# All ten sorted groups of a head in one pass, a finer split of the values, and another sharing of head 7's dense output products

## The diff under test

In heads 1 to 7 the ten sorted groups of the head before are all multiplied in the first pass; the second pass has none. The forty expert numbers are loaded by two calls in a row ahead of the turns. The second half of a second pass's context rows is turned during the next pass's projections. Stage buffers in the attention tile are taken from its last tile downwards, with a semaphore for each. The values are split in four pieces (tiles 0 to 3, 4 and 5, 6, 7) instead of three (0 to 3, 4 to 6, 7), and the second piece is split before the turns. GpSimd's gathers take another order. Head 7's output weights of its own are rounded during the scores instead of the turns. Of head 7's dense products ScalarE scales two experts a tile instead of three, VectorE adds six instead of five, and GpSimd adds two sums instead of three. The diff is given cut to its core (left out: names of semaphores, renamed waits, and the places where the pieces are renumbered):

```diff
...
@@ -634,15 +633,15 @@
         ctx_lo0 = sb(dense, "ctx_lo0", [P, S], F32R)
         ctx_lo1 = sb(dense, "ctx_lo1", [P, S], F32R)
         ctx_hi1 = sb(dense, "ctx_hi1", [P, S], F32R)
-        part_o = sb(dense, "part_o", [P, RING, PARTS, D])
+        part_o = sb(dense, "part_o", [P, RING, CHAINS, D])
         last_hi = [ctx_hi0, ctx_hi1]
         last_lo = [ctx_lo0, ctx_lo1]
         dense.close()
-        sb(sh, "kept", [P, max(3 * S + (LOADS + 2 * SPLITS) * BANK, 4 * S + RING * PARTS * D)])
-
-
-        BEGUN = [[(0, 0), (1, 1)], [(0, 2)]]
-        ADDED = [[(2, 0), (3, 1)], [(2, 0), (3, 1), (1, 2)]]
+        sb(sh, "kept", [P, max(3 * S + (LOADS + 2 * SPLITS) * BANK, 4 * S + RING * CHAINS * D)])
+
+
+        OUT_BEGUN = [(0, 0), (1, 1)]
+        OUT_ADDED = [[(2, 0), (3, 1)], [(0, 0), (1, 1), (2, 0), (3, 1)]]
 
 
         VALUE_ADDED = [(4, 0), (5, 1), (6, 0), (7, 1), (2, 0), (3, 1)]
...
@@ -711,7 +709,7 @@
 
         ADDS = E - CHAINS
         LATE_VALUES = {u: [u - 1] for u in range(1, ADDS + 1)}
-        PIECES = [slice(0, GT), slice(GT, TB - 1), slice(TB - 1, TB)]
+        PIECES = [slice(0, GT), slice(GT, TB - 2), slice(TB - 2, TB - 1), slice(TB - 1, TB)]
         VP = len(PIECES)
...
@@ -736,8 +734,11 @@
 
             return bank_of(turn, 0) if k == 2 else bank_of(pair[1], k)
 
-        def rows_bank(g):
-            return bank_of(pair[0], 0) if g == 0 else bank_of(turn, 1)
+        def rows_bank(h, b, g):
+
+            if g == 0:
+                return bank_of(pair[0], 0)
+            return bank_of(turn, 1) if groups(h, b) else bank_of(ctxp, 0)
 
         def mix_banks(k):
...
@@ -748,24 +749,23 @@
 
         def groups(h, b):
 
-            if h == 0:
-                return []
-            if h == H - 1:
-                return [(SH - 1) * NGS + k for k in range(NGS)] if b == 0 else []
-            return [(h - 1) * NGS + b * NGB2 + k for k in range(NGB2)]
+            return [(h - 1) * NGS + k for k in range(NGS)] if h > 0 and b == 0 else []
+
+        def rows_follow(h, b):
+
+            return 0 <= h < SH and not groups(h, b)
 
         def groups_before(h, b):
 
             return sum(len(groups(i, j)) for i in range(H) for j in range(B) if (i, j) < (h, b))
 
-        def stored_before(h, b):
-
-            done = [G % NGS for i in range(H) for j in range(B) if (i, j) < (h, b) for G in groups(i, j)]
-            return 16 * sum(k < NGB2 for k in done), 16 * sum(k >= NGB2 for k in done)
+        def stores_of(slot_used, heads_done):
+
+            per_head = sum(stage_of(k) == slot_used for k in range(NGS))
+            return 16 * per_head * heads_done
 
         def stage_of(G):
-            head, k = divmod(G, NGS)
-            return k % (TB if head == SH - 1 else NGB2)
+            return TB - 1 - G % NGS % TB
 
         EARLY = {9: 0, 12: 1}
         ROUND_FROM = 4
...
@@ -867,11 +867,11 @@
                         row = acc[:, n, :]
 
                         pool.wait_ge(out_done, 2 * n + 2)
-                        for j in range(PARTS):
+                        for j in range(CHAINS):
                             if j > 0:
-                                pool.wait_ge(acc_chain, n * (PARTS - 1) + j)
+                                pool.wait_ge(acc_chain, n * (CHAINS - 1) + j)
                             ins = nc.gpsimd.tensor_tensor(row, row, part_o[:, n % RING, j, :], ALU.add)
-                            if j < PARTS - 1:
+                            if j < CHAINS - 1:
                                 ins.then_inc(acc_chain, 1)
                             else:
                                 ins.then_inc(out_merged, 1)
...
@@ -913,23 +913,20 @@
                     nc.gpsimd.tensor_tensor(flat(wqk_lo), flat(wqk), f32(flat(wqk_hi)), ALU.subtract).then_inc(qk_split, 1)
 
                 for h in range(H):
-                    for b in range(B):
-                        if (h, b) == (H - 1, 1):
-                            break
-                        if (h, b) > (0, 0):
-                            scatter(*((h, 0) if b == 1 else (h - 1, 1)))
+                    if h > 0:
+                        scatter(h - 1, 1)
                         if h > 1:
-                            gather(h - 2, b, 0)
-                        if b == 1:
-                            split_next(h)
-                        elif h > 0:
-                            split_o_lo(h - 1)
-                        if (h, b) == (H - 1, 0):
                             gather(h - 2, 1, 0)
-                            gather(h - 2, 0, 1)
+                        split_o_lo(h - 1)
+                        if h > 1:
                             gather(h - 2, 1, 1)
-                        elif h > 1:
-                            gather(h - 2, b, 1)
+                    if h < H - 1:
+                        scatter(h, 0)
+                        if h > 0:
+                            gather(h - 1, 0, 0)
+                        split_next(h)
+                        if h > 0:
+                            gather(h - 1, 0, 1)
                 gather(H - 2, 0, 0)
                 gather(H - 2, 1, 0)
                 split_o_lo(H - 1)
...
@@ -952,7 +949,9 @@
                             need(pe, turn_done, p * TURNS)
                         elif i == 1:
 
-                            need(pe, rows_done, 4 * min(p, B * SH))
+                            need(pe, rows_done, 4 * min(p, B * SH) - (2 if rows_follow(*divmod(p - 1, B)) else 0))
+                        elif i == 2 and rows_follow(*divmod(p - 1, B)):
+                            rows_turn(*divmod(p - 1, B), 1)
                         m = 0
                         for k in range(DC):
                             for wt, yt in ((wqk_hi, yT_hi), (wqk_hi, yT_lo), (wqk_lo, yT_hi)):
...
@@ -1142,7 +1142,7 @@
                         for kind, t in interleaved:
                             {"values": values, "scores": scores}[kind](h, b, t)
                         if mine:
-                            experts = experts_of(mine[:NGB2])
+                            experts = experts_of(mine[:NGB2]) + experts_of(mine[NGB2:])
                         for u in range(TU + LAG):
                             if u < TU:
                                 turn_attn(h, b, u)
...
@@ -1158,15 +1158,11 @@
                             if u >= LAG:
                                 context(h, b, u - LAG)
                         for k, G in enumerate(mine):
-                            if k == NGB2:
-                                experts = experts_of(mine[NGB2:])
                             mix(h, b, k, G, experts)
                             if k + 2 < len(mine):
                                 sort_turn(mine[k + 2])
                             if k == 0 and h < SH:
                                 rows_turn(h, b, 1)
-                        if not mine and h < SH:
-                            rows_turn(h, b, 1)
                 for i in range(1, 2 * NT):
                     output(i)
...
@@ -1243,30 +1236,26 @@
                 def sort_split(G):
                     act.wait_ge(sort_ready, G + 1)
                     need(act, mix_ready, 2 * (G - SPLITS + 1))
-                    k = G % NGS % NGB2 if G // NGS < SH - 1 else G % NGS
+                    k = G % NGS
                     nc.scalar.activation(sortT_hi[:, G % SPLITS, :], sort_bank(k), ACT.Copy).then_inc(sort_hi, 1)
 
                 def mixed(k, G):
-                    if stage_of(G) < k:
-
-                        act.wait_ge(stored_low, 16 * NGB2 * (G // NGS + 1))
+                    if k >= TB:
+
+                        act.wait_ge(staged_out[stage_of(G)], stores_of(stage_of(G), G // NGS) + 16)
                     act.wait_ge(mix_ready, 2 * G + 1)
                     nc.scalar.activation(attn[:, stage_of(G), 0:BANK], mix_banks(k)[0], ACT.Copy).then_inc(mix_low, 1)
 
-                def output(i):
-
-                    n, half = divmod(i, 2)
+                def output(n):
+
                     b, t = divmod(n, TB)
-                    if i == 0:
+                    if n == 0:
 
                         act.wait_ge(norm_step, 2 * B * H)
-                    if half == 0:
-
-                        need(act, out_merged, n - RING + 1)
-                    act.wait_ge(out_ready, i + 1)
-                    for q, j in BEGUN[half]:
-                        e = half * EH + q
-                        nc.scalar.activation(part_o[:, n % RING, j, :], last_banks(i)[:, q * D:(q + 1) * D],
+                    need(act, out_merged, n - RING + 1)
+                    act.wait_ge(out_ready, 2 * n + 1)
+                    for e, j in OUT_BEGUN:
+                        nc.scalar.activation(part_o[:, n % RING, j, :], last_banks(2 * n)[:, e * D:(e + 1) * D],
                                              ACT.Copy, scale=gate_on[:, b, t, e:e + 1]).then_inc(out_scaled, 1)
 
                 for h in range(H):
...
@@ -1281,6 +1270,10 @@
                             exps(h, b, t)
                             if t == GT - 1:
```

(75 more changed lines are left out.)

## What the kernel has to compute

```python
def _L0_ffn_ref(x, q_w, k_w, v_w, o_w, sel_v_w, sel_o_w, route_scale):
    gate_v = _get_sel_gate(x, sel_v_w, rs)
    gate_o = _get_sel_gate(x, sel_o_w, rs)
    q = jnp.einsum('bsd,hpd->bhsp', x, q_w.reshape(H, P, D))
    k = jnp.einsum('bsd,hpd->bhsp', x, k_w.reshape(H, P, D))
    xv = jnp.einsum('bsd,hedp->bshep', x, v_w.reshape(H, E, D, P))
    v = jnp.einsum('bshep,bshe->bhsp', xv, gate_v)
    att = jax.nn.softmax(jnp.einsum('bhqp,bhkp->bhqk', q, k) * SCALE, axis=-1)
    ctx = jnp.einsum('bhqk,bhkp->bqhp', att, v)
    weighted = ctx[:, :, :, None, :] * gate_o[..., None]
    out = jnp.einsum('bshep,hepd->bsd', weighted, o_w.reshape(H, E, P, D))
    return out
...
x = x + _L0_ffn_ref(_L0_cond_ref(x, ...), ...)
x = x + _L1_ffn_ref(_L1_cond_ref(x, ...), ...)
```

## Baseline

| | before |
| --- | --- |
| median of 3 runs | 1422.19 us (1420.12 to 1423.38) |
| profiled execution, its time | 1422.2 us |
| its span | 1420.4 us |
| granted TensorE clock, mean | 0.958 |
| busy PE / PEld | 1308.7 us (92%) / 1090.3 us (77%) |
| busy DVE | 985.7 us (69%) |
| busy ACT | 673.7 us (47%) |
| busy POOL | 754.8 us (53%) |

### Its profile

The page is one execution under the profiler, slowest core; times in us unless marked ns, Lnnn a source line. Parts: engine busy times, 40 slices in busy tenths (PEclk is TensorE's granted clock), DMA queues, the critical chain, the costliest instruction groups (busy, mean ns, idle before and its releaser), DMA issues. The chain is left out here.

```text
span 1420.4 us, 19787 instructions
## 1 busy us (share of the span) xinstructions
PE 1308.7 (92%) x6922; PEld 1090.3 (77%) x6922; DVE 985.7 (69%) x1981; ACT 673.7 (47%) x1321; POOL 754.8 (53%) x631
## 2 busy tenths in 40 slices
PE   8159999999999999999999999999999999658898
PEld 7138787888888888888888787878888887556788
DVE  4967676767676777777676767676868577469852
ACT  4004363636363646454554545454646445235542
POOL 3400414223666667576857675767476878843300
PEclk9569999999999999999999999999999999877989
DMA  6132011221554456354726372637264953220000
GB/s 180 53 107 78 31 38 52 78 94 61 148 126 105 104 135 169 62 137 101 189 42 172 67 195 36 179 61 199 38 169 88 268 77 60 30 71 1 16 15 31
DMA packets 166373, 137.14 MB, mean 97 GB/s; under 512 B 12644, under 2 KB 161412, under 8 KB 166276
## 3 DMA queue, kind: packets, MB, share of 16 engines
q1 hardware_dynamic: 126852, 91.81, 20.9%
q0 software_dynamic: 39424, 44.07, 17.6%
HBM read 74.98 MB, written 60.82 MB: 96 GB/s over the span
## 5 line engine op out<-in xcount | busy, mean ns | idle before, releaser
L901 POOL DMA_INDIRECT acc<-out_sorted,slot x224 | 346.1, 1545 | 66.2 <-issue 64.1
L1341 DVE SCALAR_TENSOR_TENSOR part_v<-pair,gates_v,part_v 128x128 f32<-128x128 f32 x768 | 216.8, 343 | 140.9 <-ACT part_v L1191 140.9
L887 POOL DMA_INDIRECT ctx_sorted<-rows,slot x224 | 217.6, 971 | 153.1 <-DVE rows L1403 87.5
L1367 DVE TENSOR_TENSOR attnT_lo<-turn,attnT_hi 128x512 fp32r<-128x512 f32 x256 | 174.9, 688 | 64.0 <-ACT attnT_hi L1215 61.9
L1191 ACT ACTIVATE part_v<-pair,gates_v 128x128 f32<-128x128 f32 x256 | 81.7, 364 | 280.8 <-PE pair L980 280.8
L1215 ACT ACTIVATE attnT_hi<-turn 128x512 fp32r<-128x512 f32 x256 | 151.3, 598 | 77.4 <-PE turn L1023 72.9
L980 PE MATMUL pair<-wv_lo,yT_hi 128*128 128x512 f32 x512 | 162.5, 399 | 0.0
L980 PE MATMUL pair<-wv_hi,yT_hi 128*128 128x512 f32 x512 | 162.1, 398 | 0.0
L980 PE MATMUL pair<-wv_hi,yT_lo 128*128 128x512 f32 x512 | 161.1, 396 | 0.0
L1023 PEld LDWEIGHTS turn<-ident,attn 128*128 128x128 f32 x1024 | 125.5, 140 | 34.8 <-DVE attnT_lo L1367 5.2
L1023 PE MATMUL turn<-ident,attn 128*128 128x128 f32 x1024 | 151.5, 273 | 0.0
(11 more groups left out here) (287 smaller groups left out, 2935.0 us busy)
## 6 DMA issues: line engine op xcount, KB each, us to landing
out_sorted<-attn SPq DMA_DIRECT2D x70, 512.0 KB, 5.2
sorted_ctx<-ctx_sorted SPq DMA_DIRECT2D x70, 256.0 KB, 4.3
raw<-in_L_ffn_v_w_dram SPq DMA_DIRECT2D x16, 512.0 KB, 5.4
raw<-in_L_ffn_o_w_dram SPq DMA_DIRECT2D x8, 1024.0 KB, 9.7
ctx_sorted<-zeros SPq DMA_DIRECT2D x2, 2560.0 KB, 13.0
ctx_sorted<-rows,slot POOLq DMA_INDIRECT x224
acc<-out_sorted,slot POOLq DMA_INDIRECT x224, 3.9
acc<-in_x_dram SPq DMA_DIRECT2D x4, 512.0 KB, 5.3
```

The lines of the kernel that those rows point to most:

```text
L887: nc.gpsimd.indirect_dma_start(out=ctx_sorted[h % 2], out_offset=bass.IndirectOffsetOnAxis(ap=slot[:, s, h, b * TB + t:b * TB + t + 1], ax ...
L901: nc.gpsimd.indirect_dma_start(out=acc[:, n, :], out_offset=None, in_=out_sorted[h % 2], in_offset=bass.IndirectOffsetOnAxis(ap=slot[:, s, ...
L1341: ins = nc.vector.scalar_tensor_tensor(out=part_v[:, n % RING, j, :], in0=value_banks(t)[:, e * P:(e + 1) * P], scalar=gates_v[:, n, h, e: ...
L1367: nc.vector.tensor_tensor(attnT_lo[:, u % PT, :], bank_of(turn, n), f32(attnT_hi[:, u % PT, :]), ALU.subtract).then_inc(turn_done, 1)
```

## On the chip

The edit cost 0.61% of the run time.

| | before | changed |
| --- | --- | --- |
| median | 1421.72 us (1420.12 to 1423.38, 6 executions) | 1429.97 us (1425.59 to 1436.50, 6 executions) |
| ratio | | 1.0061, 95% interval 1.0047 to 1.0075 |
| profiled execution, its span | 1420.4 us | 1434.8 us |
| granted TensorE clock, mean | 0.958 | 0.957 |

The change makes the kernel slower by 0.61%. The changed kernel's executions also lie 11 us apart, where those of before lie 3 us apart, and the profiled one is the slowest of them.

The account below looks back on a forecast made before the run. The prediction took TensorE to bound the kernel and summed its gaps: -11 - 5 - 1 + 28 + 6 = +17 us. It forecast slower, 1438 us, range 1416 to 1454 us, with chance 0.72 for slower.

Parts of the forecast that it names:

- Forty numbers at once: Ahead of the turns in heads 1 to 7: 8.2 us of loads against a 4.2 us lead, +28 us, plus +6 us clock.
- The strongest way to the other side: Ahead of the turns, the sequencer's lead hides forty loads too, only the gaps count: 1405 us; faster by over 0.2% given 0.20.
- The finer value split: Before the context products: tiles 4 and 5 ready earlier, fifteen waits for the values' low half nearly all removed, -11 us.
- The second load of numbers in head 7: Between head 7's groups: its 3.2 us without issue and an estimated 1.6 us of slower products go, -5 us.
- The dense products: At the dense products: the 11.3 us wait set by GpSimd's eight gathers stays, two sums instead of three give -1 us.
- Ten groups in one pass fit, as head 7 ran ten already: In the first passes of heads 1 to 7: ten sorted groups in one pass fit, no cost counted.

## Looking back

### Why the direction was right and the reasons were wrong

The prediction was slower, 1438 us in a range of 1416 to 1454. Measured were 1429.97 us against 1421.72 us, a ratio of 1.0061 (1.0047 to 1.0075). The direction was right by luck: the term that made it, 34 us for forty expert numbers loaded at once, was worth nothing, and two costs that the sum did not have took its place. (The sum itself, +17 us on 1422.2, gives 1439 us.)

**The main cause: the loads of the sorted groups land late beside the stores of the results.** With all ten groups of a head in one pass, TensorE takes a group every 1.8 to 1.9 us, and each 256 KB load of a group is issued behind a 512 KB store of another's result, while the DMA engines' mean share is 1.00 (315 GB/s, in the window that holds head 2's groups). TensorE waited 10.2 us for those loads in the profiled execution. With the stores alone issued four groups later, so that all ten follow the last load, the changed kernel took 1410.49 us, 19.5 us less than the change and 12 us less than the kernel before in the same series (ratio 0.9913, 0.9879 to 0.9946), and those waits were gone. The cleaner measure is 10.4 us: with the long splits of heads 1 to 6 already taken out (the second cause, below), the same move of the stores brought 1422.54 to 1412.11 us. SyncE itself was not late: in head 2 of the change it issued the last load 0.3 us after its buffer came free, but the group could be turned only 6.9 us after that issue, and 5.0 us after it with the stores behind. Whether the loads land late because the stores stand ahead of them on the queue or because both share the DMA engines was not taken apart; with the weight split moved and the stores later too, the share was 1.03 for 4 us inside the groups and TensorE did not wait, which speaks against the share alone. Pass by pass, with the 4.1 us of each long split taken off, the first passes of heads 1 to 6 take 0.7 to 2.9 us less with the later stores alone and head 7's 1.7 us less, 14.1 us together.

**The second cause.** In these traces VectorE's operations with both inputs in SBUF are held off while GpSimd splits weights in SBUF. A value split of 0.28 us took 3.92 us in three heads of the changed kernel's profiled execution, as long as GpSimd's run of three weight splits, and each time the pass took 4.1 us more. In the kernel before GpSimd had been idle for 9.5 to 17.6 us when these weights became ready (read in heads 2 to 4); with the finer split added to that kernel, VectorE was held 1.15 us. In the changed kernel a gather ends at that moment. In the three long cases, and in the one with the later stores, it ends just as VectorE's split starts; in the short ones that have a gather just ahead it ends 0.3 us earlier. Why that makes the difference is open. With the weight split moved ahead of the gathers, so that GpSimd waits for its weights there, the kernel took 1422.54 us, 7.4 us less than the change, with no long split in heads 1 to 6. With the gathers left where they are and GpSimd waiting for VectorE, the same value split took 0.28 us, even where a gather ended just as it started, so it is the overlap with the weight splits that counts and not the gathers alone. That run took 1434.93 us all the same, as TensorE's waits for sorted groups grew from 10.2 to 25.7 us. The Trainium skill, page "SBUF — State Buffer", section "SBUF: two separate sides", says that VectorE and GpSimd share a pair of ports under an exclusive lock, which a VectorE operation with two SBUF inputs needs too against a GpSimd operation that reads SBUF, and that the loser blocks for the other's whole instruction. The trace agrees on the block, but here it lasted for a run of three instructions (3.92 us), and in head 7, in the kernel with both the weight split moved and the stores later, for one of four (a merge of 4.65 us).

**Forty numbers at once, predicted +28 us and +6 us for the clock: wrong, 0 us.** The step that failed is the length of the loads. The prediction set a lead of 4.2 us against 8.2 us for forty numbers, twice the 4.1 us that twenty cost between two groups of head 7. The lead was about right: the loads start 4.1 us ahead of the first transpose (32.53 and 36.65 us into the pass). But ahead of the turns the two instructions, twenty numbers each, took 2.9 to 3.1 us together, and the same profile of the kernel before that gave the prediction its 4.1 us shows twenty numbers in 1.36 to 1.54 us there and in 3.90 us between the groups. Why the place matters so much is open. In the changed kernel the first transpose follows the scores with no idle time, and it comes at the same 36.65 us as in a pass that loads no numbers. The strongest way to the other side, that the lead hides them, was what happened. A lead bound by the queue would be longer than this: the Trainium skill, page "Advanced Engine Details and Errata", section "Engine Queue Depths", gives TensorE a queue of 64. By it, 32 pairs of weight load and product at the 0.235 us of the scores make 7.5 us, an estimate from that figure. No run here shows a lead of that length.

**The finer value split, predicted -11 us: mis-sized, about -4 us in the trace.** Alone it gave 1419.32 us (ratio 0.9977, 0.9962 to 0.9991). The fifteen waits of 0.73 us went, but the remaining small split stands where GpSimd's weight split starts: VectorE is held 1.15 us instead of 0.28, the next turned piece is late, and TensorE waits 0.39 us there. A pass gained 0.24 us. With GpSimd made to wait, the group products start another 0.83 us earlier (59.22 instead of 60.05 us into the pass), which is the part that the hold took back.

**The second load of numbers in head 7, predicted -5 us: right.** Head 7's first pass went from 82.5 to 77.7 us once the stores were later; with the change itself to 79.4 us, as waits for the groups took 1.7 us back.

**The dense products, predicted -1 us: right.** TensorE's one wait went from 11.3 to 9.5 us, and the stretch from the first to the last product from 59.2 to 58.4 us. It is still set by GpSimd's eight gathers between the two batches: ScalarE waits 14.0 us for the first sum of GpSimd behind them.

**"Ten groups in one pass fit, as head 7 ran ten already": wrong.** In the kernel before no pass waited for a sorted group, five a pass at the same 1.8 us each, nor did head 7 with its ten. There, head 7 stopped for 3.2 us between the fifth and the sixth group and then ran some products at 0.42 instead of 0.28 us. That pause, which the same prediction counted as a cost, may be where its loads caught up; no run took it away alone, so this is not shown.

**Not counted.** Head 1 starts 4.4 us earlier in the changed kernel. In head 0 the transposes of the second half of the rows no longer wait 0.7 us twice for ScalarE, as they did in the kernel before; the rest of the 4.4 us was not taken apart.

```profile
PE turn L1059 <- ACT ctxT L1240: 1.4, 2, 0.7
```

**The sum**, in the profiled execution, up to the dense products: loads behind stores +14.1, three long splits +12.2, another hold in head 7's second pass (a merge of 2.86 us) +1.8; head 0 -4.4, heads 1 to 6 otherwise -4.2 (137.4 instead of 138.1 us each), head 7 -4.8 and -1.0: +13.7 us, as was read. The kernel with the later stores alone is the yardstick for each pass, so the terms add up by their making; what the runs test are the first two. The median is 8.3 us above before, not 14, so these sizes are those of one execution, the slowest of six, which had three long splits. That others had fewer is inferred from the spread and was not seen. Open is also why the later stores alone left one long split where the change had three; so the 19.5 us of that run are more than the loads' share.

### What to carry to other kernels

When a stage is packed more tightly, look at the order in which one queue issues what the bottleneck waits for and what nobody waits for yet: putting the stores behind the loads was worth 10.4 us here with the long splits of heads 1 to 6 out of the way, more than the 8.3 us that the change cost. A wait that is removed in front of TensorE can come back one operation later; ask what the operation that you put there shares with the engine next to it. And a number once seen hidden (twenty loads) gives a lower bound of the lead, not its size; and what it costs in one place is not its cost in another: the row of the load itself, 1.4 us in one place and 3.9 us in the other, stood in the profile before.

### What the hardware showed that was not expected

- A 128x128 operation of VectorE with both inputs in SBUF took 0.28 us free, 1.15 us beside one weight split of GpSimd (1.28 us each), 3.92 us beside a run of three and 4.65 us beside a run of four. Whether it met one or three went with 0.3 us in the end of the gather ahead of that run. Operations with one input in PSUM (0.67 to 0.69 us for the turned pieces) kept their length beside such runs.
- One load of twenty numbers into registers took 1.36 to 1.70 us on TensorE's sequencer ahead of the turns, and 3.90 and 5.19 us between two groups of head 7.
- With GpSimd's weight split, and with it its later scatters and gathers, started some 5 us later, TensorE's waits for plain loads were 25.7 instead of 10.2 us at the same amount of data.
